# A fused decoder layer on eight cores: TensorE's ten filler turns ahead of the first attention left out

## The edit

The ten letters M are taken out of TensorE's string. All other letters keep their order, and the other engines' strings are the same. (The string is wrapped anew every 100 letters, which is why the whole of it stands in the full diff; here is its beginning.)

```diff
     TENSOR: (
-        "MMMMMIIMIIIMMMIKIMIVIUKUUVVIUUIVVUUIKVUVVUIUVIUVIVUUVVIUVVKUIVXVUUXIUUVVIUVIABUIVUBABAUVIAABVBIUBAAV"
+        "IIIIIIKIIVIUKUUVVIUUIVVUUIKVUVVUIUVIUVIVUUVVIUVVKUIVXVUUXIUUVVIUVIABUIVUBABAUVIAABVBIUBAAVBAIBABATBA"
```

More of the change, by code:

```diff
@@ L256 @@
     TENSOR: (
-        "MMMMMIIMIIIMMMIKIMIVIUKUUVVIUUIVVUUIKVUVVUIUVIUVIVUUVVIUVVKUIVXVUUXIUUVVIUVIABUIVUBABAUVIAABVBIUBAAV"
[L258 to L264, removed]
+        "IIIIIIKIIVIUKUUVVIUUIVVUUIKVUVVUIUVIUVIVUUVVIUVVKUIVXVUUXIUUVVIUVIABUIVUBABAUVIAABVBIUBAAVBAIBABATBA"
+        "BSTXASBXTSFTKFFFFFTKDSFDFFDSFCFDICFCDTCFTICTFSTFISDFSTSFTDFCDTSDTSFCTSFFCTSIFFTCDIFSCTFSFIDCFXSFTFXC"
+        "FDFTSKCFDFTSCKTCTCIDFCTDFCTSDFSDIDSTFSFFDSDCTDICFFDFCFSFTISCFDTFIFTSFFTCDSITFCSFXFSFTFCXSTFFTFFTKCFS"
+        "DFFFDCKFCDFICFFTDCICSFTSDISFDFSFDFFSCDSTDFFCFDSCTDIFSTCFDTIFFDSIFTCFFCTXDFSTFXFSTFFCTSKTCFTDFSFCFDKD"
+        "CFFFDICFTDFTFCDITCFFDSTDSDISDFSDTFFIFFFSCDSFCFSIFCFTFDSCTIFDSCTFCFXFTFSXFSFFFTSCFFTCFSTFCTFFCFFFDFCT"
+        "CDKFCFSFDSKSTSTDFSCFDFFFFCTSCTFFSFCFTSFCSFTFFFTCXFSFTXDFSDFFFDFCFDFSDFSFFFFTDCCTFDCTFCTDCFFCDSDSTSDK"
+        "STDFCTSFFCDFSCFFTSDKSFCDFFDCDFXCFDXFDFCFFDFFDCFFCFFCFDFCFFCFFFCFDFDDFCDCFFCDCDDCDFCDFFFDCFFDCDFFFFFG"
+        "FFGGGGGFFFFGGGFGFGFFGGFFFGFFGGGFFGGGGFGGGGGGGGFGFFFGGG"),
 }
```

## The program it belongs to

```python
# x, ctx: (128, 128, 256) float32
x = x + attention(layernorm(x))            # W_q; latent = LN(x @ W_dkv); k, v from the latent;
                                           # rotary on q and k; causal, 16 heads of 16; W_o
x = x + cross_attention(layernorm(x), ctx) # w1..w4 with biases b1..b4, 16 heads, no mask
x = x + moe_ffn(layernorm(x))              # a shared expert (width 256) and the top 2 of 8 experts (width 128)

def attention(x):
    q = (x @ W_q) -> heads
    lat = x @ W_dkv
    lat = (lat - mean) * rsqrt(var + eps) * gamma + beta
    k, v = lat @ W_uk, lat @ W_uv          # -> heads
    q, k = rope(q), rope(k)
    return softmax(causal(q @ k.T / 4)) @ v @ W_o
```

## Where the time went without the edit

| | |
|---|---|
| time, median of 3 runs | 446.27 us (443.0 to 493.45) |
| profiled execution: its own time | 443.32 us |
| span of its slowest core (core 5) | 441.6 us |
| spans of the eight cores | 437.3 to 441.6 us |
| mean granted TensorE clock of the eight cores | 0.980 to 0.988 |
| busy, share of the span: PE / DVE / ACT / POOL | 91% / 78% / 55% / 50% |
| filler turns (x40): busy, mean of one | 8.3 us, 385 ns |

### Profiler output for the unedited kernel

One profiled execution on the slowest core, in us unless ns is written; L12 is line 12 of the kernel. 1 busy time (PEld: TensorE's weight loads), 2 busy tenths in 40 slices (PEclk: granted clock), 3 DMA queues, 4 the chain that ended last, 5 costly groups with the idle time before them and its releaser, 6 DMA issues.

```text
span 441.6 us, 12294 instructions; the slowest of 8 cores (437.3 to 441.6 us)
## 1 busy us (share of the span) xinstructions
PE 401.5 (91%) x4858; PEld 343.3 (78%) x4858; DVE 344.5 (78%) x899; ACT 241.3 (55%) x489; POOL 219.9 (50%) x236
## 2 busy tenths in 40 slices
PE   6458878887999989999999999999999999888996
PEld 5347676766788878898889878887888889767885
DVE  3558899989959998989987989868976876677432
ACT  4335556854387658763687367545674653352331
POOL 4728577441277544564455553583166224402674
PEclk9699999979999999999999999999999999999999
DMA  7454515632411232214042222123411041002201
GB/s 200 136 146 119 161 46 165 177 91 71 153 34 36 65 104 90 88 48 132 31 133 61 63 62 94 46 58 86 125 35 38 6 155 39 1 27 96 97 1 48
DMA packets 43845, 37.16 MB, mean 84 GB/s; under 512 B 5644, under 2 KB 40844, under 8 KB 42764
## 3 DMA queue, kind: packets, MB, share of 16 engines
q1 hardware_dynamic: 43788, 36.38, 28.1%
HBM read 21.38 MB, written 2.16 MB: 53 GB/s over the span
## 4 chain that ended last, share of the span: by engine, by line
PE 56%; DVE 21%; POOL 6%; issue 5%; DMA 4%; SPq 4%; ACT 3%; POOLq 0%; DVEq 0%; ACTq 0%
PE gate_up_bank L1278 16%; PE down_bank L1278 8%; PE score_bank L1455 8%; PE setup_bank L1278 7%; PE out_bank L1484 5%; PE out_bank L1278 4%; DVE top_score L1181 3%; PE out_bank L1492 2%; DVE rotary_parts L1104 2%; DMA rotary_sb<-in_rotary_table 2%; SPq L674 2%; PE out_bank L1499 1%; SPq L665 1%; DMA q_packed_crosso<-cross_qk_lo 1%; DMA x_halves<-in_wide 1%
## 5 line engine op out<-in xcount | busy, mean ns | idle before, releaser
L1278 PE MATMUL gate_up_bank<-xT_hi_ffn,wide_hi 128*128 128x256 f16 x280 | 76.4, 273 | 0.4 <-DVE gated L1248 0.4
L1278 PE MATMUL gate_up_bank<-xT_hi_ffn,wide_lo 128*128 128x256 f16 x280 | 76.3, 272 | 0.0
L1278 PE MATMUL gate_up_bank<-xT_lo_ffn,wide_hi 128*128 128x256 f16 x280 | 76.2, 272 | 0.0
L953 ACT ACTIVATE probs<-score_bank 128x512 f32<-128x512 f32 x102 | 59.9, 597 | 27.9 <-PE score_bank L1455 26.4
L1181 DVE TENSOR_REDUCE top_score<-score_bank 128x4 f32<-128x512 f32 x102 | 68.7, 684 | 8.0 <-PE score_bank L1455 7.2
L836 POOL TENSOR_TENSOR hidden_lo<-hidden,hidden_hi 128x512 f16<-128x512 f32 x35 | 40.6, 1161 | 54.9 <-ACT hidden_hi L989 54.9
L830 POOL TENSOR_TENSOR hidden<-hidden,coef_rows 128x512 f32<-128x512 f32 x28 | 35.8, 1279 | 40.9 <-DVE hidden L1255 37.6
L803 POOL TENSOR_SCALAR_AFFINE_SELECT probs<-probs 128x512 f32<-128x512 f32 x64 | 41.1, 656 | 27.5 <-ACT probs L953 27.3
L814 POOL TENSOR_TENSOR rotary_parts<-rotary_parts 128x512 f32<-128x512 f32 x16 | 20.3, 1269 | 35.7 <-DVE rotary_parts L1104 35.7
L989 ACT CAST hidden_hi<-hidden 128x512 f16<-128x512 f32 x35 | 21.6, 617 | 28.4 <-POOL hidden L830 28.3
L934 ACT CAST score_bank<-causal_bf 128x512 f32<-128x512 bf16 x48 | 28.2, 591 | 10.0 <-DVE top_score L1181 9.1
(11 more groups left out here) (288 smaller groups left out, 1204.7 us busy)
## 6 DMA issues: line engine op xcount, KB each, us to landing
coef_rows<-coef_scratch_ffn SPq DMA_DIRECT2D x7, 1024.0 KB, 4.9
x_in<-in_x SPq DMA_DIRECT2D x8, 256.0 KB, 3.2
ctxT_in<-in_ctxT SPq DMA_DIRECT2D x16, 128.0 KB, 3.1
x_again<-in_x SPq DMA_DIRECT2D x8, 256.0 KB, 3.4
q_packed_selfo<-self_qk_hi SPq DMA_DIRECT2D x64, 32.0 KB
k_packed_selfo<-self_qk_hi SPq DMA_DIRECT2D x32, 64.0 KB, 2.4
k_packed_crosso<-cross_qk_hi SPq DMA_DIRECT2D x32, 64.0 KB, 2.6
q_packed_crosso<-cross_qk_hi SPq DMA_DIRECT2D x32, 64.0 KB, 2.4
```

The lines of the kernel that those rows point to most:

```text
L953: nc.scalar.activation(probs[s][:, g * HG:(g + 1) * HG, :], bank[:, :].rearrange("p (h q) -> p h q", h=HG), ACT.Exp, scale=SCORE_SCALE).th ...
L1278: last = mm(dst, a, b, start=(n == 1 and not opened), stop=(closes and n == 3 * len(pairs)), skip_group_check=True)
```

## Measured

New time over old: 1.0034, so close to no change.

The time is 445.13 us (median of 19 runs, 443.27 to 447.45) against 443.82 us for the kernel before in the same comparison: ratio 1.0034, 95% interval 1.002 to 1.0048. The same change was compared twice more during the experiments, and there the ratio was 0.9996 and 0.9997. Executions in which the four cores of a die ran at a lower clock and the time was 455 us or more, as in the 493.45 us of the kernel before, are left out of all ratios and means.

The account below looks back on a forecast made before the run. In the first 36 us TensorE waits for x, weight splits and the rotary table; afterwards it is busy. 1.3 + 1.1 - 0.5, about +2 us, perhaps 1 more, on 443 to 446 us gave 447.5 us, range 443 to 452.

Parts of the forecast that it names:

- The leading fillers hold nothing up: Before the first norm turn: the first twenty filler turns end at 6.70 us, before x is normalised at 6.73; nothing gained there.
- The first rotary product comes 1.0 us later: First query projection at half clock ends near 12.1 us instead of 10.85, so VectorE's rotary product starts 1.0 us later.
- The small products behind it add 0.3 us: Small latent products behind the first rotary product add 0.3 us; with its lateness some 1.3 us stay.
- 0.5 us come back where the twelve fillers held the value projection: Twelve filler turns at 19.29 us hold the value projection back by 0.5 to 1 us; removing them gives back 0.5.
- The later two projections cost 2.6 us, of which 1.5 are hidden: Context's key projection and second block's projection lose 1.3 us each at half clock; waits for weights hide 1.5 of 2.6.
- Perhaps 1 us more where the clock rises late in the dense work: Dense work after 30 us: a later rise of the clock perhaps costs 1 us more.
- The level: Starting time the loss was added to: fast runs of the kernel before, 443 to 446 us, giving 447.5 us.
- The time moves with the core that was read: Whole kernel: TensorE is busy nearly without a break after 36 us, so a delay of the beginning carries to the end.
- The way to the other side: real work wakes the clock as well, or the lateness is hidden: Beginning: real work wakes the clock or packing transfers hide lateness; only the twelve fillers' hold goes: about 443.5 us, no chance given.

## Looking back

### Why the prediction was right about the first projection and wrong in the sum

**The main cause.** The loss is the first query projection, which runs at the half clock and so ends late. Without the fillers TensorE runs its twelve matmuls at 1.2 GHz on all eight cores (0.21 us apart instead of 0.11), where before four of the eight ran all of them at 2.4 GHz; VectorE's first rotary product, which reads the result, starts at 12.11 us in the mean of the cores instead of 11.15. With the five leading fillers alone taken out the mean span of the cores grew by 1.16 us. With all fillers kept and the same projection pushed back by 1.2 us at the full clock it grew by 1.29 us. So a late first projection costs about a microsecond, and the clock is only what made it late here. The second part is the second block's norm turn and projection at the half clock: with the five later fillers alone taken out, +0.74 us. With all of them gone the mean span grew by 0.91 us on one chip and 0.66 on another, less than the parts together; why isn't known. The time, which is that of the slowest core, rose by 0.34% in the larger comparison and not at all in two others.

**Step by step.**

- *The leading fillers hold nothing up.* Right: the norm turns start at 6.89 us (core 0), where x is ready, against 6.78 (core 5).
- *The first rotary product comes 1.0 us later.* Right in the mean, 12.11 against 11.15 us, but not by the path that was read from core 5, where the rotary table's transfer ended VectorE's wait. Before, only four of the eight cores ran all twelve matmuls at the full clock; in the other four it fell to the half within the first five. And only on two of the eight, cores 5 and 7, was the table the last to come; on the other six VectorE waited for TensorE before as well. For core 5 itself the product was at 11.87 against 11.11.
- *The small products behind it add 0.3 us.* About right, 0.2: from the first rotary product to the second it was 8.64 instead of 8.46 us in the mean of the cores.
- *0.5 us come back where the twelve fillers held the value projection.* Wrong, that term is zero. On core 5 they did hold it by 0.85 us (1.28 us behind VectorE's second rotary product without them, 2.13 with them), but the next work, the key projection of the context, waits for a weight split and started 3.33 to 3.34 us behind that product either way.
- *The later two projections cost 2.6 us, of which 1.5 are hidden.* Mis-sized in its terms: 1.1 us were to stay, 0.6 did. The key projection costs nothing: from its start to the next norm turn it was 2.61 us slow and 2.62 fast, since the turn had waited 1.15 us for x. The norm turn was forgotten: from it to the projection 2.52 us instead of 2.06. The projection costs about 1.2. From the first rotary product to the third it was 17.96 us on a core before and 19.7 to 20.0 on the cores whose matmuls were still slow at 31 us; on those where they were fast by 29 us it was 18.4 to 18.7. But three of the eight cores before took 19.2 to 20.0 us as well, since ScalarE waited up to 2.6 us for a weight transfer there. In the mean of the cores the difference is 0.6 us.
- *Perhaps 1 us more where the clock rises late in the dense work.* This is the term that missed most, for the forecast of 447.5 us takes it in full. The clock rose at 28 to 33 us instead of 21 to 23, and what that cost is in the second block's projection already. Behind it the sign is the other: before, five of the eight cores had the clock fall to the half once between 31 and 42 us; after, none had. The stretch from the third to the fifth rotary product took 20.88 us instead of 21.43, which gives back 0.55. Sum at the fifth product: 0.96 + 0.59 - 0.55 = 1.00 us, where the prediction's terms add up to 1.9 and, with the extra microsecond, 2.9. Further on, in this pair of traces, the lateness grew to 1.93 us at the ninth product (119 us), half a microsecond of that in the stretch just ahead of it, of which more below.
- *The level.* 447.5 us against a measured 445.13: too high by 2.4 us. The 3 us were added to 444.5, the middle of the two times of 443 and 446; the larger comparison gave 443.8. The 1.9 us without the extra microsecond, on that level, would have given 445.7.
- *The time moves with the core that was read.* The prediction took one core, 5, for all, and whether the slowest core follows the mean is not settled. Over the runs of the two later comparisons the slowest core stood 2.6 us (442.14 - 439.52) above the mean before and 2.0 without fillers (442.40 - 440.43), 2.4 and 1.6 in the other. So 0.91 and 0.66 us of lateness in the mean became +0.26 and -0.09 us in the slowest core, each with an error of 0.3. Against that, in the 19 runs of the larger comparison the slowest core of the kernel without fillers stood 2.4 us above the mean (443.47 - 441.08), and with the five leading fillers alone taken out it grew as much as the mean, by 1.17 against 1.16 us. In one pair of traces the latest core at the fifth rotary product stood at 52.88 us before and at 52.85 after, but in another trace without fillers at 53.94.
- *The way to the other side: real work wakes the clock as well, or the lateness is hidden.* The first half is refuted: in all four traces without the leading fillers the projection was slow on every core. The second holds in part: in the trace with only the five leading fillers gone the lateness shrank from 0.98 us at the first rotary product to 0.47 at the third, where three cores had waited for weights before.

The Trainium skill, page "TensorE: Matmul & The Clock Gate", section "What's actually happening", says that the throttled clock is the default and activity releases it, and that the moment varies from run to run. The traces agree as far as they go: the first projection was slow on every core without leading fillers, and with them fast from end to end on four of eight cores in one trace, on five of eight in another, and on eight of eight where twenty or more further turns followed the norm turn.

**What stays open.** The three comparisons of one and the same change gave 1.0034, 0.9996 and 0.9997, and the intervals of the first and the second just fail to meet (1.002 to 1.0048; 0.9975 to 1.0017); whether the chip makes the difference wasn't tried. How the lateness gets from the first rotary product to the end isn't shown either: with the projection pushed back at the full clock it was 1.18, 0.57, 0.39 and 1.08 us at the first, third, fifth and eighth product, and with the five leading fillers gone 0.98, 0.47 and 0.24 at the first three of these and nothing at the ninth, while the mean spans over all runs grew by 1.29 and 1.16 us. Last, the path to 119 us: in the kernel before and in the three traces without any filler a core takes, between the eighth and the ninth rotary product, 35.1 to 35.6 us if its clock holds and 36.0 to 38.0 if it falls between 90 and 108 us. It fell there in three of eight cores before, in 6, 5 and 6 of eight in the three traces without any filler, and, between 88 and 108 us, in two or three of eight in each of the four traces with a part of the fillers or more of them. Core 0 and core 2 of the kernel after show the two kinds (windows; the number behind the five engines is the granted clock):

```profile
92.00:101.00 9.00, 8.04 (x49) 6.15 (x49) 6.85 (x20) 2.83 (x6) 4.03 (x4) 0.62 0.38 103
...
92.00:101.00 9.00, 6.34 (x56) 4.61 (x56) 8.75 (x26) 4.67 (x10) 5.50 (x6) 1.00 0.37 103
```

The first took 37.95 us for that stretch, the second 35.07. Why a kernel without any filler meets this fall more often is not known.

### What to carry to other kernels

Filler work for the clock is worth what the next real product on the critical chain would lose at the half clock: here 1.0 us for twelve matmuls of 256 columns, and nothing for the twelve of the key projection that sat behind a wait anyway. Put it into the gap right ahead of that product: with twenty more turns in the wait behind the norm turn the projection was fast on all cores and the kernel 0.36% faster (its mean core by 0.21 us only, so the projection need not be the whole reason), while thirty-two overran the wait and made it 0.33% slower. Where the time is that of the slowest of many cores, look at all cores' traces before summing: here the one core that was read waited for a transfer that only one other core waited for. And do not add a mere possibility in full to the sum: the microsecond for a late rise of the clock was the largest miss.

### What the hardware showed that was not expected

- The recorded clock can't be relied on at the start of a trace. Six of the eight cores of the kernel after have it at 1.00 from the start to 90 us and beyond, though their matmuls were 0.21 us apart until 26 to 31 us. Core 0 of the kernel after is said to have 1.00 over the whole beginning, with the projection's matmuls at 0.42 us and 0.21 apart; only from the first change that was recorded on is the column true, as in core 4, whose key projection has the same 0.42 us. Windows 24 to 28 us of core 5 and of core 4, which issued the key projection alike:

```profile
24.00:28.00 4.00, 3.64 (x16) 2.26 (x15) 1.60 (x3) 2.20 (x5) 1.70 (x2) 1.00 0.65 159
...
24.00:28.00 4.00, 3.50 (x16) 2.14 (x14) 1.60 (x3) 2.20 (x5) 1.56 (x2) 0.50 0.66 175
```

  The mean clock of a core is misleading for the same reason: in the mean of the eight cores it rose from 0.984 before to 0.991 without fillers, and that kernel's beginning is the slower one. The spacing of matmuls tells the truth.
- Cores of one execution differ in when the clock rises and falls with the same instructions. Behind the same twenty turns, four cores of the kernel before ran the projection fast, and in core 0 it slowed after the third matmul.
